# A transformer block with a 32-expert feed-forward: the first norm is made one step ahead, and the second norm is finished as rows on VectorE

## The edit

The pipeline gets a stage `ta` ahead of t0: statistics, root and `n1` of a tile are made a step before its transpose, and on VectorE `n1` stands behind `qT` instead of ahead of the reciprocal `k_rec`. In the second norm VectorE makes `h2_mid` = (x - mean) * (1 + cb) and then `h2` = h2_mid * rstd + sb as rows; scale and shift come as rows from wider setup products. TensorE transposes `h2` once, ScalarE copies it plainly into `h2T`, and copies `row` from `h2` in SBUF. The normalization on ScalarE, `ln2_shift` on VectorE and the transpose back on TensorE are gone.

```diff
-STAGES = 6
+STAGES = 7
 # over_tiles: for step in range(0, 8); loop(4, TB // 2, 0); range(TB, TB + 8); loop(TB // 2 + 4, NT // 2, 1)
...
 # TensorE, setup: rows of chunks 2..5 of wmod, 512 wide, instead of chunks 2 and 5 and eight narrow products
-                for h, chunk in ((0, 2), (1, 5)):
+                for h in range(2):
...
-                                       wmod_sb[:, j, chunk * D:(chunk + 1) * D], start=(j == 0), stop=(j == KD - 1))
+                                       wmod_sb[:, j, 512 * (h + 1):512 * (h + 2)], start=(j == 0), stop=(j == KD - 1))
...
 # TensorE, step
-                if t4:
-                    if t2:
-                        ge(pe, s["att_raw"], 2 * t2.n + 1)
-                    for j in range(KD):
-                        mm = pe.transpose(ps[:, A_BANK, j * P:(j + 1) * P], h2T[:, t4.p, j, :], ident[:, :])
-                    mm.then_inc(s["rowT_mm"], 1)
...
-                    ge(pe, s["n2_d"], t3.n + 1)
+                    ge(pe, s["h2_d"], t3.n + 1)
                     for j in range(KD):
-                        mm = pe.transpose(ps[:, KV_BANK, j * P:(j + 1) * P], n2[:, j * P:(j + 1) * P], ident[:, :])
+                        mm = pe.transpose(ps[:, KV_BANK, j * P:(j + 1) * P], h2[:, j * P:(j + 1) * P], ident[:, :])
...
 # ScalarE, step
-                    for j in range(KD):
-                        i = act.activation(h2T[:, t4.p, j, :], ps[:, KV_BANK, j * P:(j + 1) * P], ACT.Identity,
-                                           bias=modcol2[:, 0, j, t4.b:t4.b + 1], scale=modcol2[:, 1, j, t4.b:t4.b + 1])
+                    act.copy(h2T[:, t4.p, :, :].rearrange("p j t -> p (j t)"), ps[:, KV_BANK, 0:D]).then_inc(s["h2T_d"], 1)
...
-                    ge(act, s["rowT_mm"], t4.n + 1)
+                    ge(act, s["h2_d"], t4.n + 1)
                     ge(act, scattered[t4.p], 16 * TOPK * t4.pair)
-                    act.copy(row[:, t4.p, 0:D], ps[:, A_BANK, 0:D]).then_inc(s["row_d"], 1)
+                    act.copy(row[:, t4.p, 0:D], h2[:, :]).then_inc(s["row_d"], 1)
...
-                if t3:
-                    ge(act, s["ln2_shift_d"], t3.n + 1)
-                    ge(act, s["n2T_mm"], t3.n)
-                    act.activation(n2[:, :], x_of(t3.n), ACT.Identity, bias=ln2_shift[:, :], scale=ln2_rstd[:, :])
...
 # VectorE, step: bn_stats, bn_aggr, ln1_var of ta instead of t0, at the same places
-                if t0:
-                    ge(dve, s["ln1_rstd_d"], t0.n + 1)
-                    ge(dve, s["nT_d"], t0.n)
-                    dve.tensor_scalar(n1[:, :], x_of(t0.n), ln1_mv[:, 0:1], ln1_rstd[:, :], ALU.subtract, ALU.mult)
 # k_rec, x1, q_soft, bn_stats, slot_of, bn_aggr, slot, ln2_var of the step
+                    dve.scalar_tensor_tensor(out=h2_mid[:, :], in0=x_of(t3.n), scalar=ln2_mv[:, 0:1], in1=modrow[:, t3.b, 2, :],
+                                             op0=ALU.subtract, op1=ALU.mult).then_inc(s["h2_mid_d"], 1)
 # e_rec, kept, slot_i, top, weight, top_at, top_neg
                     ge(dve, s["ln2_rstd_d"], t3.n + 1)
-                    ge(dve, s["n2_d"], t3.n)
-                    dve.scalar_tensor_tensor(out=ln2_shift[:, :], in0=ln2_mv[:, 0:1], scalar=-1.0, in1=ln2_rstd[:, :],
-                                             op0=ALU.mult, op1=ALU.mult).then_inc(s["ln2_shift_d"], 1)
+                    ge(dve, s["h2T_mm"], t3.n)
+                    ge(dve, s["row_d"], t3.n)
+                    ge(dve, s["h2_mid_d"], t3.n + 1)
+                    dve.scalar_tensor_tensor(out=h2[:, :], in0=h2_mid[:, :], scalar=ln2_rstd[:, :], in1=modrow[:, t3.b, 1, :],
+                                             op0=ALU.mult, op1=ALU.add).then_inc(s["h2_d"], 1)
 # idx, qT
+                if ta:
+                    ge(dve, s["ln1_rstd_d"], ta.n + 1)
+                    ge(dve, s["nT_d"], ta.n)
+                    dve.tensor_scalar(n1[:, :], x_of(ta.n), ln1_mv[:, 0:1], ln1_rstd[:, :], ALU.subtract, ALU.mult)
 # chosen, q_max, q_off, state
```

More of the change, by code:

```diff
@@ L119, in fixed @@
         body(*[fixed_tile(step - s) for s in range(STAGES)])
-    for step in range(0, 6):
+    for step in range(0, 8):
         fixed(step)
@@ L129, in loop @@
                 body(*[looped_tile(step, pair, s, batch) for s in range(STAGES)])
-    loop(3, TB // 2, 0)
-    for step in range(TB, TB + 6):
+    loop(4, TB // 2, 0)
+    for step in range(TB, TB + 8):
         fixed(step)
-    loop(TB // 2 + 3, NT // 2, 1)
+    loop(TB // 2 + 4, NT // 2, 1)
     for step in range(NT, NT + STAGES - 1):
@@ L205, in adaln_kernel @@
         ws2_gated = sb("ws2_gated", [P, B, KD, D])
-        modrow = sb("modrow", [P, B, 2, D])
+        modrow = sb("modrow", [P, B, 4, D])
         modcol = sb("modcol", [P, 2, KD, B])
-        modcol2 = sb("modcol2", [P, 2, KD, B])
         ident = sb("ident", [P, P])
@@ L232, in adaln_kernel @@
         wmod_sb = view(KD, 6 * D)
-        g_size = view(B * 2, D)
+        g_size = view(B, 2, D)
         phase(7424)
@@ L239, in adaln_kernel @@
         qm = view(KD, 2, P); qT = view(2, KD, P); kT = view(2, KD, P)
-        att = view(PAIRS, KD, 2, P); yT = view(KD, P); h2T = view(2, KD, P); n2 = view(D)
+        att = view(PAIRS, KD, 2, P); yT = view(KD, P); h2T = view(2, KD, P); h2 = view(D); h2_mid = view(D)
         phase(6400)
@@ L249, in adaln_kernel @@
         ln2_stats = sb("ln2_stats", [P, 6]); ln2_mv = sb("ln2_mv", [P, 2]); ln2_var = sb("ln2_var", [P, 1])
-        ln2_rstd = sb("ln2_rstd", [P, 1]); ln2_shift = sb("ln2_shift", [P, 1])
+        ln2_rstd = sb("ln2_rstd", [P, 1])
         row = sb("row", [P, 2, ROW])
@@ L306, in adaln_kernel @@
             att_mm att_raw y_mm y_out ds_mm state_d proj_mm x1_d
-            ln2_stats_d ln2_mv_d ln2_var_d ln2_rstd_d ln2_shift_d n2_d n2T_mm h2T_d logit_mm logits_d rowT_mm row_d
+            ln2_stats_d ln2_mv_d ln2_var_d ln2_rstd_d h2_mid_d h2_d h2T_mm h2T_d logit_mm logits_d row_d
             top_d top_at_d top_neg_d e_all_d e_top_d idx_d chosen_d rank_mm rest_mm slot_of_d slot_d kept_d
-            e_rec_d weight_d slot_i_d modcol2_mm modcol2_d sums_clear
+            e_rec_d weight_d slot_i_d sums_clear
             table_steps rounded_d tail_i_d wide_d table_mm table_d
@@ L402, in _, with keep @@
             sp.dma_start(slots[E * REGION:E * REGION + P, :], no_row[:, :]).then_inc(s["nobody_in"], 16)
-            def keep(t0, t1, t2, t3, t4, t5):
+            def keep(ta, t0, t1, t2, t3, t4, t5):
                 if t4:
@@ L424, in first_groups @@
                 load_group(1, 1)
-            over_tiles(sp, keep, {NT + 2: first_groups})
+            over_tiles(sp, keep, {NT + 3: first_groups})
             for g in range(2, EARLY):
@@ L516, in _, with step @@
                              pattern=[[HD, 8], [0, HD]], channel_multiplier=-1).then_inc(s["const_done"], 1)
-            def step(t0, t1, t2, t3, t4, t5):
-                if t0:
-                    ge_all(gp, (s["ln1_var_d"], t0.n + 1), (s["n1_d"], t0.n))
+            def step(ta, t0, t1, t2, t3, t4, t5):
+                if ta:
+                    ge_all(gp, (s["ln1_var_d"], ta.n + 1), (s["n1_d"], ta.n))
                     gp.tensor_tensor(ln1_rstd[:, :], ln1_var[:, :], minus_half[:, :], ALU.pow).then_inc(s["ln1_rstd_d"], 1)
                 if t3:
-                    ge_all(gp, (s["ln2_var_d"], t3.n + 1), (s["n2_d"], t3.n))
+                    ge_all(gp, (s["ln2_var_d"], t3.n + 1), (s["h2_d"], t3.n))
                     gp.tensor_tensor(ln2_rstd[:, :], ln2_var[:, :], minus_half[:, :], ALU.pow).then_inc(s["ln2_rstd_d"], 1)
@@ L533, in gate_weights @@
                 gp.wait_ge(s["shared_in"], 48)
-                gp.wait_ge(s["gate_steps"], 4)
+                gp.wait_ge(s["gate_steps"], 5)
                 for b in range(B):
                     for j in range(KD):
-                        gp.tensor_tensor(ws2_gated[:, b, j, :], ws2_sb[:, j, :], modrow[:, b, 1, :], ALU.mult)\
+                        gp.tensor_tensor(ws2_gated[:, b, j, :], ws2_sb[:, j, :], modrow[:, b, 3, :], ALU.mult)\
                             .then_inc(s["ws2_gated_d"], 1)
@@ L558, in finish @@
                 ge_all(gp, (s["y_sum_d"], n + 1), (s["out_d"], n - 1))
-                gp.tensor_tensor(y_gated[:, t % 2, :], y_sum[:, t, :], modrow[:, b, 1, :], ALU.mult).then_inc(s["y_gated_d"], 1)
+                gp.tensor_tensor(y_gated[:, t % 2, :], y_sum[:, t, :], modrow[:, b, 3, :], ALU.mult).then_inc(s["y_gated_d"], 1)
                 ge(gp, out_sent[t], 16 * turn)
@@ L593, in modulation_rows @@
             def modulation_rows(b):
-                for h, chunk in ((0, 2), (1, 5)):
+                for h in range(2):
                     for j in range(KD):
-                        mm = pe.matmul(ps[:, A_BANK + 2 * b + h, 0:D], c_wide[:, j, b, :],
-                                       wmod_sb[:, j, chunk * D:(chunk + 1) * D], start=(j == 0), stop=(j == KD - 1))
+                        mm = pe.matmul(ps[:, A_BANK + 2 * b + h, :], c_wide[:, j, b, :],
```

(74 more changed lines are left out.)

## The computation

```python
# x: [2, 2048, 256], c: [2, 256]
mod = (silu(c) @ wmod).reshape(2, 6, 1, 256)
sa, ca, ga, sb, cb, gb = (mod[:, i] for i in range(6))
ga = (2 * (ga >= 0) - 1) * maximum(abs(ga), 0.25)          # gb alike
h = layernorm(x) * (1 + ca) + sa
x = x + ga * attn(h)          # 16 heads, causal linear attention:
                              # q = softmax(q * s) / cumsum(exp(k * s) + 1e-6), y_t = q_t . sum_{u<=t} k_u v_u^T
h = layernorm(x) * (1 + cb) + sb
x = x + gb * ffn(h)           # shared SwiGLU, and the top 4 of 32 experts by softmax(h @ Wg), 512 x 4 pairs each at most
...
```

## Where the time went without the edit

| | |
|---|---|
| time, median of 3 runs | 780.78 us (780.52 to 782.4) |
| the profiled execution's own time | 783.19 us |
| its span | 781.6 us |
| busy in the span | PE 691.1, DVE 491.1, ACT 448.9, POOL 387.5 us |
| busy in 200 to 300 us of the span (token stage) | PE 93.4, DVE 76.7, ACT 74.3, POOL 46.3 us |
| busy in 400 to 600 us (expert blocks) | PE 191.0, DVE 114.8, ACT 119.6, POOL 111.1 us |
| granted clock of PE, mean of the execution | 0.949 |

### Profiler output for the unedited kernel

How to read it: one execution, slowest core, us unless ns; L and a number is a source line. 1 busy time by engine, 2 the same in 40 slices (tenths; PEclk the granted TensorE clock), 3 DMA queues, 4 the chain that set the end, 5 groups by cost and what they waited for, 6 DMA issues and landing times.

```text
span 781.6 us, 19900 instructions
## 1 busy us (share of the span) xinstructions
PE 691.1 (88%) x4772; PEld 518.4 (66%) x4773; DVE 491.1 (63%) x2297; ACT 448.9 (57%) x1140; POOL 387.5 (50%) x468
## 2 busy tenths in 40 slices
PE   5689999999899999998395999999999999979990
PEld 5357666666566666666244788888888788845550
DVE  2467777787577877775243565656565566528774
ACT  1258777877578777776221666666666666630100
POOL 2001455544555444444462566666566566547666
PEclk9589999999899999999597999999999999998996
DMA  9994221111121111113146555555555455439984
GB/s 293 308 303 155 72 72 70 64 58 67 59 73 65 59 63 63 70 70 125 71 155 183 157 158 152 154 157 156 160 157 160 145 159 158 131 110 324 318 290 143
DMA packets 73829, 111.54 MB, mean 143 GB/s; under 512 B 11447, under 2 KB 56380, under 8 KB 73793
## 3 DMA queue, kind: packets, MB, share of 16 engines
q1 hardware_dynamic: 57088, 72.15, 30.7%
q0 software_dynamic: 14592, 36.87, 13.0%
q10 hardware_dynamic: 2112, 2.10, 0.8%
HBM read 63.47 MB, written 51.78 MB: 147 GB/s over the span
## 4 chain that ended last, share of the span: by engine, by line
PE 42%; DMA 4%; issue 4%; SPq 2%; POOL 2%; DVE 1%; ACT 1%; POOLq 0%; DVEq 0%; ACTq 0%
PE ps L785 17%; PE ps L807 8%; PE ps L657 6%; PE ps L800 4%; PE ps L667 2%; PE ps L794 2%; DMA pair_rows<-work,dest 1%; DMA w<-pair_rows 1%; DMA slots<-row,slot_i 1%; SPq L364 1%; POOL slots L528 1%; POOL w L559 1%; DMA slots<-no_row 1%; SPq L356 0%; DMA work<-slots 0%
## 5 line engine op out<-in xcount | busy, mean ns | idle before, releaser
L551 POOL DMA_INDIRECT pair_rows<-work,dest x160 | 156.7, 979 | 122.5 <-issue 95.0
L785 PE MATMUL ps<-w,work 128*128 x640 | 166.3, 383 | 0.8 <-ACT work L929 0.3
L528 POOL DMA_INDIRECT slots<-row,slot_i x128 | 125.4, 979 | 61.9 <-issue 56.5
L785 PEld LDWEIGHTS ps<-w,work 128*128 128x128 f32 x640 | 122.0, 192 | 19.3 <-issue 2.9
L807 PE MATMUL ps<-w2e,work 128*128 x320 | 95.9, 382 | 0.9 <-DVE work L1227 0.7
L1227 DVE COPY work<-ps 128x128 f32<-128x128 f32 x160 | 46.9, 293 | 77.7 <-PE ps L794 76.0
L936 ACT ACTIVATE work<-ps,wt 128x256 f32<-128x256 f32 x160 | 75.7, 473 | 15.0 <-PE ps L807 2.7
L926 ACT ACTIVATE work<-ps 128x128 f32<-128x128 f32 x160 | 44.3, 277 | 64.1 <-PE ps L785 64.1
L524 POOL TENSOR_TENSOR ln_rstd<-ln_var,minus_half 128x1 f32<-128x1 f32 x32 | 17.6, 550 | 114.0 <-issue 75.2
L929 ACT COPY work<-ps 128x256 f32<-128x256 f32 x160 | 59.5, 372 | 25.0 <-PE ps L800 16.2
L832 ACT ACTIVATE work<-ps 128x1024 f32<-128x1024 f32 x64 | 65.4, 1023 | 12.7 <-PE ps L626 12.7
(11 more groups left out here) (178 smaller groups left out, 1420.3 us busy)
## 6 DMA issues: line engine op xcount, KB each, us to landing
work<-slots SPq DMA_DIRECT2D x160, 136.0 KB
w<-pair_rows SPq DMA_DIRECT2D x32, 512.0 KB, 4.7
w2e<-in_L_ffn_W_dram SPq DMA_DIRECT2D x1, 4096.0 KB, 23.8
h2T_dram<-work SPq DMA_DIRECT2D x32, 128.0 KB, 1.8
out_dram<-w SPq DMA_DIRECT2D x32, 128.0 KB, 3.7
x_all<-in_L_attn_x_dram SPq DMA_DIRECT2D x3, 1280.0 KB, 12.9
pair_rows<-work,dest POOLq DMA_INDIRECT x160
slots<-no_row SPq DMA_DIRECT2D x17, 136.0 KB, 3.1
```

The source lines that it names most:

```text
L528: gp.indirect_dma_start(slots, bass.IndirectOffsetOnAxis(ap=slot_i[:, t5.p, k:k + 1], axis=0), row[:, t5.p, :], None).then_inc(scattered[t ...
L551: gp.indirect_dma_start(pair_rows, bass.IndirectOffsetOnAxis(ap=dest[:, q, :], axis=0), yb[:, q % 4, :], None, bounds_check=N * TOPK - 1, ...
L785: mm = pe.matmul(ps[:, 2 + q % 2, 0:2 * HE], xbT[:, q, j, :], w13[:, ds(e, 1), j, :].rearrange("p o n -> p (o n)"), start=(j == 0), stop=( ...
```

## Timing with the edit

Faster: a run takes 3.6% less time than it did.

The changed kernel takes 752.79 us (median of 3 runs, 752.77 to 754.11) against 780.78 us: a ratio of 0.9641, 95% interval 0.9616 to 0.9667, 28.0 us by the medians. The profiled execution of after took 752.79 us with a span of 751.2 us; the one of before lay 2.4 us above its median, so the spans differ by 30.4 us, and that is the sum that the two traces split up.

What follows compares the result with a forecast made beforehand. It took TensorE, 93% busy, plus its row-tile wait to bound the token step: 0.9 us wait and 0.2 us transposes, about 1.0, less perhaps 0.1 for new waits; 0.9 over about 31 steps is 28, so 780.8 - 28 = 753 us, range 744 to 767.

Steps and rivals of the forecast that it cites:

- TensorE's wait for the row tile goes: Token stage: with the normalized row tile ready a step ahead, TensorE's one wait shown in each step disappears.
- Its size, 0.9 us a step: TensorE's wait for the row tile in the token stage: 8.9 us over 10 steps, 0.9 us each, goes.
- The steps are all alike, 31 of them: Token stage: a net saving of 0.9 us a step, taken over about 31 steps, gives 28 us.
- The transposes back count only in part, 0.2 us a step: TensorE's transposes back to rows, 0.4 us a step, save some 0.2, as ScalarE's 0.80 us scaling still holds the key product.
- The start costs 1 to 2 us and the drain gives it back: Further stage and wider setup products cost perhaps 1 to 2 us at the start; draining steps return about as much.
- VectorE's new work, 0.7 us a step, just fits: Two 256-column operations, 0.41 us each, less a tiny one, fit into VectorE's waits of 1.7 and 0.7 us a step.
- its other side, 802 us: If VectorE sets the step and its old waits move elsewhere, 0.7 us a step over 31 is lost; slower: chance 0.03.

## Review

### Why the prediction was right in its sum, and where it was not

The prediction said 753 us and 752.79 us were measured. The agreement within a microsecond is luck: it priced 31 like steps at 0.9 us, where the traces show 23 us from 24 full steps, 6.7 us from two steps at a stall, and a start and an end other than it had them. The main cause of the gain is that VectorE no longer waits, ahead of its reciprocal, for a root that GpSimd makes behind four scatters. Before, that wait closed a ring: VectorE's row tile and reciprocal, the sum with the projection, the weights for the scatter, four scatters on GpSimd (4.86 us), the root 0.03 us behind them, the row tile again. Its parts, 10.27 us, follow each other with no slack and are the whole step. Two runs show the ring from both sides. With both norms as they were and only the fourth scatter of each tile issued behind the root, the kernel took 763.1 us against 781.7 us beside it, and the step fell from 10.3 to 9.5 us. With the first norm made a step ahead but the row tile left ahead of the reciprocal, the changed kernel took 788.4 us against 782.2 us, and the step was 10.7 us. In the kernel before itself, the two full steps ahead of the first scatter took 9.39 and 9.46 us, and the first with scatters 10.50 us. The prediction saw that the root came late, but not why: it counted idle time of TensorE and had no term for the queue ahead of the root.

**TensorE's wait for the row tile goes: right.** It went wholly; between 200 and 300 us TensorE is busy 99.7 us, where it was 93.4. With the first norm ahead alone the kernel took 750.3 us against 782.2 us beside it, so this is the whole gain.

**Its size, 0.9 us a step: wrong as a price for a usual step, nearly right by accident.** The 8.9 us over 10 steps held one wait of 3.37 us at the batch boundary, where the tiles of the second sequence begin; eight others show 0.64 to 0.85 us, and one step has none. What a usual wait really cost was 0.82 us, since the start of the transpose moved from 1.18 us to 0.36 us behind the start of the product ahead of it. The shown idle time, 0.65 us, counts from that product's end at 0.53 us, though the transpose can start 0.36 us behind its start.

**The steps are all alike, 31 of them: wrong.** The prediction didn't speak of the boundary. There four products of GpSimd for the gated shared weights, 2.76 us, stood ahead of the root; TensorE stood idle for 3.37 us and then ran at half speed (projection products 1.91 us instead of 1.03 us, mean granted clock 0.70 over 10 us). With these four products moved to the end of the token stage, and nothing else, the kernel took 776.7 us against 781.7 us. In the change the root is wanted much later, so the stall is gone: 6.7 us of the 31.2 us that the last tile's key product (TensorE's product for keys and values, once a tile) moved came in the two steps there. The 24 other full steps gave 23 us together, most of them 0.9 to 1.0 us each.

**The transposes back count only in part, 0.2 us a step: right in kind, too large.** The prediction saw that ScalarE's scaling, 0.81 us, ends after them anyway. But it took them for 0.4 us of TensorE's time, their busy time; from their start to the next product's start they hold it for 0.22 us. From transpose to key product the time fell by 0.13 us. With the transposes put into the changed kernel again, the step was 0.11 us longer and the kernel took 754.4 us, which the times can't tell from 752.8 us; in the traces the last key product comes 2.3 us later, counted from the first.

**The start costs 1 to 2 us and the drain gives it back: wrong in size and sign.** The first key product came 4.7 us later, behind setup products of twice the width and two more operations of 0.68 us on VectorE. Of this 0.7 us come with the first norm ahead alone. From the first tile to the fourth the change then took 6.2 us less, of which 5.6 us also come with the first norm ahead alone; no run shows more of the cause. So start and filling together gained 1.5 us. From the last key product to the first product of the expert blocks the change lost 1.3 us.

**VectorE's new work, 0.7 us a step, just fits: right, by the order that the change gives.** The two operations took 0.48 us each, less 0.16 us, so 0.8 us. VectorE has 0.8 us of waits a step left. But whether it fits was decided by the place, not by the sum of its waits: one of the two stands ahead of the weights for the scatter. With the second norm changed alone, the ring holds it, the step rises from 10.3 to 10.8 us, and the kernel took 798.1 us against 782.2 us. So the loss that the prediction named as its other side, 802 us, is near what this half does without the first, though by another way: not all of VectorE's new work counts, but the one operation in the ring.

So the half of the change that spares TensorE work, the second norm as rows, brings no gain. The first norm ahead alone, with a ratio of 0.9596 (0.9563 to 0.9628), is at least as good as both together, 0.9641 (0.9616 to 0.9667). The two intervals overlap; the traces say why the second half doesn't pay: 0.1 us a step won, 2.7 us from the first key product to the last, and a first key product that comes 4.0 us later.

### What to carry to other kernels

Where an engine waits for a short operation of another, look at what stands ahead of that operation in the other's queue, and follow it back until the first engine comes again. That the pieces add up to the step proves nothing, as any way round does; if each piece also starts as soon as the one before it ends, that ring sets the step. Here the work taken off TensorE, outside the ring, gave nothing while the ring stood: TensorE's wait only grew from 0.65 to 1.33 us. Moving a single scatter gave 18.6 us. The step falls only as far as the next limit, here TensorE at 9.5 us. Before a mean wait is multiplied by a count of steps, look at its longest one.

### What was not expected of the hardware

In the kernel before, TensorE stood idle from 197.70 to 201.08 us. The granted clock fell within that wait, at 200.0 us, from 1.00 to 0.50 (1.2 GHz), and was back at 1.00 (2.4 GHz) only at 206.9 us, 5.8 us after TensorE had work again. The projection's products took 1.91 us instead of 1.03, the key products 3.46 us instead of 1.96, and the query's after them their usual 1.03 us. Waits of 0.64 to 0.85 us in each step left it at 1.00.

A scatter's span on GpSimd isn't its landing. One ended at 222.66 us, and ScalarE's copy into the same buffer was let go only at 225.41 us, 2.75 us later. By the Trainium skill, page "Perfetto Trace Analysis", section "DMA Instruction — SWDGE (GPSIMD)", the profiler ends such an instruction when the last descriptor has been made, not when the data has moved; by that rule, the trace agrees. GpSimd itself is held for 1.27 us from one scatter's start to the next, of which 0.30 us shows as no work.
